# Context attention: VectorE's program for three double batches written out in place of a loop

**Trace summary.** How to read it: one execution, slowest core, us unless ns; L and a number is a source line. 1 busy time by engine, 2 the same in 40 slices (tenths; PEclk the granted TensorE clock), 3 DMA queues, 4 the chain that set the end, 5 groups by cost and what they waited for, 6 DMA issues and landing times.

```text
span 1413.6 us, 23848 instructions
## 1 busy us (share of the span) xinstructions
PE 1356.3 (96%) x8774; PEld 1124.5 (80%) x8774; DVE 988.9 (70%) x1498; ACT 629.6 (45%) x1325; POOL 678.0 (48%) x467
## 2 busy tenths in 40 slices
PE   7999899999999998899999999999999999999998
PEld 4677678768877776799899899999778887766886
DVE  4456666678659998687787787877546777955555
ACT  3534443353333334566666666666324545441000
POOL 3342567758746676431431431500464655625663
PEclk9999999999999999999999999999999999999999
DMA  4121223323233231000000001000231221312231
GB/s 145 51 72 47 61 74 97 90 68 97 82 125 90 89 87 55 11 26 26 1 24 24 1 24 35 19 2 1 63 101 59 76 75 61 90 38 82 90 97 67
DMA packets 30892, 85.63 MB, mean 61 GB/s; under 512 B 3408, under 2 KB 3536, under 8 KB 30544
## 3 DMA queue, kind: packets, MB, share of 16 engines
q1 hardware_dynamic: 30800, 84.43, 19.1%
HBM read 83.37 MB, written 1.05 MB: 60 GB/s over the span
## 4 chain that ended last, share of the span: by engine, by line
PE 78%; DVE 10%; ACT 5%; issue 4%; POOL 2%; DMA 0%; DVEq 0%; ACTq 0%; POOLq 0%
PE psum L867 23%; PE psum L868 21%; PE psum L869 21%; PE psum L1390 4%; DVE part_max L2539 2%; PE psum L895 2%; PE psum L903 1%; ACT expo L1926 1%; DVE sq_sum L2769 1%; DVE q_pair L2119 1%; ACT expo L1921 1%; ACT expo_t L1933 1%; PE psum L1300 1%; POOL wpair L658 1%; PE psum L1583 1%
## 5 line engine op out<-in xcount | busy, mean ns | idle before, releaser
L655 POOL TENSOR_SCALAR wpair<-landing 128x1024 fp32r<-128x1024 f32 (+3 forms) x116 | 108.0, 931 | 393.7 <-PE psum L869 277.3
L658 POOL TENSOR_TENSOR wpair<-landing,wpair 128x1024 fp32r<-128x1024 f32 (+3 forms) x116 | 238.8, 2059 | 9.7
L867 PE MATMUL psum<-xn,wpair 128*128 128x512 f32 (+1 forms) x552 | 214.2, 388 | 4.0 <-POOL wpair L658 2.8
L868 PE MATMUL psum<-xn,wpair 128*128 128x512 f32 (+1 forms) x552 | 209.2, 379 | 0.0
L869 PE MATMUL psum<-xn,wpair 128*128 128x512 f32 (+1 forms) x552 | 208.8, 378 | 0.0
L2119 DVE TENSOR_TENSOR expo_t<-psum,expo_t 128x512 fp32r<-128x512 f32 (+1 forms) x224 | 143.4, 650 | 76.6 <-ACT expo_t L1933 68.7
L1933 ACT CAST expo_t<-psum 128x512 fp32r<-128x512 f32 (+1 forms) x224 | 124.3, 565 | 122.7 <-PE psum L1390 122.7
L867 PE MATMUL psum<-expo_t,kv_pair 128*128 128x256 f32 (+1 forms) x416 | 133.8, 322 | 0.2 <-DVE expo_t L2119 0.2
L1390 PE MATMUL psum<-const,expo 128*128 128x128 f32 (+1 forms) x832 | 127.9, 273 | 4.0 <-DVE expo_t L2119 3.2
L867 PEld LDWEIGHTS psum<-xn,wpair 128*128 128x128 f32 x552 | 104.4, 189 | 29.2 <-issue 3.1
L2539 DVE TENSOR_REDUCE part_max<-psum 128x1 f32<-128x804 f32 x126 | 121.1, 987 | 5.9 <-PE psum L869 3.1
(11 more groups left out here) (318 smaller groups left out, 3281.3 us busy)
## 6 DMA issues: line engine op xcount, KB each, us to landing
landing<-in_weights SPq DMA_DIRECT2D x75, 512.0 KB, 3.5
landing<-in_weights SPq DMA_DIRECT2D x105, 256.0 KB, 2.6
kv<-in_ctx SPq DMA_DIRECT2D x8, 832.0 KB, 4.4
landing<-in_weights SPq DMA_DIRECT2D x15, 320.0 KB, 2.9
rope_k<-in_rope_k SPq DMA_DIRECT2D x1, 1664.0 KB, 7.3
const<-in_constants SPq DMA_DIRECT2D x1, 1184.0 KB, 8.7
x<-in_x SPq DMA_DIRECT2D x4, 256.0 KB, 4.1
out<-x SPq DMA_DIRECT2D x1, 1024.0 KB, 4.3
```

The lines of the kernel that those rows point to most:

```text
L655: pool.tensor_scalar(wpair[:, slot, 0, 0:width], landing[:, slot, 0:width], 1.0, 1.0, ALU.mult, ALU.mult).then_inc(chunk_high, 1)
L658: pool.tensor_tensor(wpair[:, slot, 1, 0:width], landing[:, slot, 0:width], wpair[:, slot, 0, 0:width].bitcast(F32), ALU.subtract).then_in ...
L867: pe.matmul(out, w(0), act(0), start=start, stop=False)
L868: pe.matmul(out, w(0), act(1), start=False, stop=False)
```

**Starting point.**

| what | before |
|---|---|
| median time of 3 runs (lowest to highest) | 1411.98 us (1411.81 to 1415.77) |
| the profiled execution's own time; its span in the profile | 1415.37 us; 1413.6 us |
| busy share of the span: TensorE, VectorE, ScalarE, GpSimd | 96%, 70%, 45%, 48% |
| TensorE busy in 700 to 760 us, in 760 to 820 us | 59.46, 57.67 us of 60 |
| VectorE busy in the same stretches | 48.04, 46.19 us of 60 |
| VectorE idle just before the first subtraction of the second and of the third double batch, put down to "issue" | 2.70, 2.84 us |
| TensorE's longest waits there, for VectorE's low part of the exponentials | 1.26, 1.26 us |
| granted TensorE clock in 640 to 1000 us | 1.00 of full speed |

**Reference program.**

```python
def _L1_xattn_ref(hidden_q, kv_c, Wq, w_kc_q, w_kc_kv, W_qr, W_kr, Wo):
    ...
    kv_r = _apply_rope(kv_c, sin_k[None], cos_k[None])
    q_r = jnp.einsum('bshq,hqr->bhsr', q_big, W_qr)
    k_r = jnp.einsum('bld,hdr->bhlr', kv_r, W_kr)
    scores = jnp.einsum('bhsr,bhlr->bhsl', q_r, k_r)
    attn = jax.nn.softmax(scores, axis=-1)
    ctx_c = jnp.einsum('bhsl,bld->bhsd', attn, kv_r)
    ctx_lat = jnp.einsum('bhsd,hkd->bhsk', ctx_c, w_kc_kv)
    ctx = ctx_lat.transpose(0, 2, 1, 3).reshape(Bv, Sv, H * K)
    return ctx @ Wo.T
```

**Patch.** VectorE's hardware loop over the first three double batches becomes a loop of the program that builds the kernel, so its instructions stand three times in VectorE's code, with constant addresses and constant semaphore counts. The arithmetic, its order and all waits stay; TensorE's and ScalarE's loops stay as they are.

```diff
                 for q in range(2):
                     exp_t_in(0, 0, q, TURN_BANKS[q])
-                with dve.Fori(0, B // 2 - 1) as i:
+                for i in range(B // 2 - 1):
                     units(i, False)
                 units(B // 2 - 1, True)
```

**Outcome.** New time over old: 0.9961, so close to no change.

| what | before | after |
|---|---|---|
| median of 11 runs each (lowest to highest) | 1413.59 us (1411.81 to 1417.51) | 1409.29 us (1407.38 to 1410.49) |
| the profiled execution's own time; its span | 1415.37; 1413.6 us | 1409.20; 1407.4 us |

The ratio of the times is 0.9961, with a 95% interval of 0.9951 to 0.9971. Of 1413.59 us that is 5.5 us, with 4.1 to 6.9 us as the interval. The two medians themselves differ by 4.3 us (their quotient is 0.9970), which lies inside it. Either way it is a small gain, clear of the noise. The first three runs of before had a median of 1411.98 us; eleven have 1413.59 us.

What follows compares the result with a forecast made beforehand. TensorE was taken to bound the context attention, stopping for VectorE at its two loop steps back. Removing them saves 2.04 + 2.35 = 4.4 us: 1412.0 - 4.4 = 1407.6 us, range 1405.3 to 1411.0 us.

Steps and rivals of the forecast that it cites:

- What bounds the stage, and that the steps are on its path: Context attention: TensorE bounds it, busy over 96%; VectorE's two loop steps back, 2.84 and 2.99 us, lie on the path.
- The size: Context attention: removing VectorE's two steps back saves 2.04 and 2.35 us, 4.4 us together.
- The time itself: Whole kernel: 1412.0 - 4.4 = 1407.6 us, range 1405.3 to 1411.0 us.
- The term that was off is the base: Whole kernel before the change: 1412.0 us, from which the 4.4 us gain was subtracted.
- Written-out code costs nothing: VectorE's last double batch: written-out code runs at the loop's inside pace, 52.03 against 51.98 us, and its seam is free.
- The fear: VectorE's three written-out double batches: a 2.84 us instruction wait in each, 1416.1 us; slower by over 0.3% had chance 0.06.
- Register work saves nothing: Within VectorE's units: removing register work gains nothing more, since batches of 51.98 and 52.03 us agree.
- That a step back of VectorE costs about 2.2 us each, and the other engines' are hidden under work: Attention loops: VectorE's steps back cost 2.04 and 2.35 us; ScalarE's and TensorE's stay, hidden under work.

**Why the prediction was right, and where it was not.**

**The main cause.** In the kernel before, VectorE's loop over double batches stood in its program such that its 286 instructions lay in four blocks of 128, as the places of the instruction fetches show (13, 139 and 265 instructions behind the loop's head). At each step back the head had to be fetched again: 2.84 and 2.99 us from the branch to the next instruction, with packets of 8192 bytes on the instruction queue, the first 1.0 us behind the branch. Each pause held up the row maximum and the low parts of the first unit of the next double batch, TensorE stopped 1.26 us and then about 0.25 us for them, and the batch took 2.25 us longer. The change removes both steps back: 4.6 us less at the end of the attention. The number that shows the cause: with the loop kept whole and only its head moved to place 0, which put its body into three blocks of 128, the gaps were 0.29 and 0.27 us and the time 1410.45 us (0.997 of before); with the head moved to place 111 (four blocks of 128) the gaps were 2.93 and 2.73 us and the time 1413.40 us (0.9996). That some gain would come because the pauses vanish was forecast; why they were there was not, and the forecast needed no reason for them, since the change removes both steps.

**What bounds the stage, and that the steps are on its path: right.** The prediction read the two pauses from the chain of waits and TensorE's stops behind them. Both vanished together.

**The size: right.** It took the cost of a step back from the batches with one against the batch that runs out of the loop, 2.04 + 2.35 = 4.4 us. The trace of after shows 2.25 + 2.25 us, and 4.6 us at the end of the attention. The medians differ by 4.3 us, and the ratio of the times gives 5.5 us (4.1 to 6.9). The two profiled spans differ by 6.2 us, and 1.6 us of that is a stretch of half clock in the next stage (0.50 of full speed in 1075.0 to 1077.5 us) that the profiled run of before had and that of after had not. With the clock held equal the gain is of the same size: at a mean granted clock of 0.996, on one chip, the kernel before took 1413.57 us (median of eight runs), and with only the first double batch written out, which left no pause either, 1409.64 us (six runs), 3.9 us less.

**The time itself: 1407.6 us forecast, 1409.29 us measured.** The term that was off is the base. The prediction subtracted from 1412.0 us, the median of three runs, and eleven runs have 1413.59 us. Less 4.4 that is 1409.2 us. That it comes within 0.1 us of the measured time is in part luck, as the eleven runs of before alone spread over 5.7 us.

**Written-out code costs nothing: right.** The fear was one pause of 2.84 us for each double batch of straight code, 1416.1 us in all. After has no such pause: its batches take 51.8 to 52.1 us, against 52.0 us inside the loop of before and in its last double batch.

**Register work saves nothing: right.** With five steps back in a short body and all counts in registers, the kernel took 1409.88 us (0.9969 of before, interval 0.9956 to 0.9981), with the loop written out 0.9961 (0.9951 to 0.9971); the intervals overlap widely.

**That a step back of VectorE costs about 2.2 us each, and the other engines' are hidden under work: wrong as a mechanism.** The sum didn't depend on it, since the change removes both steps, but anything else drawn from it would have failed. With the first double batch alone written out, one step back was left and should have cost 2.2 us; it cost nothing (gap 0.29 us, time 0.9961 of before), as the body had moved by 146 places and now lay in three blocks. And ScalarE's steps back are not hidden, they are cheap: 0.21 and 0.20 us from its branch to its next instruction, in the trace of before and of after alike. The trace of before held a warning: VectorE's two later loops, of 11 and 21 instructions, step back again and again in it with gaps of at most 0.25 us. The prediction took a property of where the code stood for a property of the branch.

**The block's size.** The expectations for the moved heads count in blocks of 256 and of 128. Packets have 8192 bytes, fetches follow each other by 126 to 132 of VectorE's records, and a body that lay in two blocks of 256 but four of 128 (its head at place 111) paid in full, 2.93 and 2.73 us. Of the two sizes it is 128 that fits.

What is left open: whether a body over four blocks always pays, as all three that did had their head within some 18 instructions of a block's end; what announcing the step back would do for a body that is not held; and why some kernels, the one before among them, fell to a lower granted clock more often than the written-out one.

**What to carry to other kernels.**

A pause of "issue" between a loop's branch and its first instruction, with packets on the instruction queue right behind the branch, was here the fetch of the loop's head. It belonged to the place of the loop and not to the loop: one double batch written out ahead of it moved its head by 146 records, and the gap fell from 2.84 and 2.99 us to 0.29 us. A shorter body (gaps of 0.25 to 0.29 us), or a head moved so that the body lay in three blocks of 128 in place of four (0.29 and 0.27 us), removed it as well as writing the loop out did: 0.997 of before for both, against 0.996. Before a price is put on "a step back", compare the gaps behind the branches of all loops in the same trace, of the same engine and of the others. Let more than three runs set the base where the sum is 0.3%, and compare runs at the same granted clock.

**What the runs showed that was not expected.**

- The same 286 instructions had a gap at their step back of 2.7 to 3.0 us or of 0.2 to 0.3 us, by place alone.
- VectorE's instructions came in packets of 8192 bytes. The first step back of the kernel before moved three of them within 5.1 us, at 1.0, 3.5 and 6.0 us behind the branch, and VectorE went on 1.9 us after the first, before the second had come.
- With the head at place 239 the branch over the padding at the loop's entry paid in the same way: 2.9 us to the next instruction, with a packet 1.0 us behind it, and 2.5 us of it reached the end of the first unit.
- Once the body lay in three blocks, nothing more was fetched for it: with the head at place 0 the instruction queue moved no packet from 680 to 800 us, a whole double batch.
- The profiled run of before had one stretch at half clock more than that of after, near 1075 us (0.50 of full speed in 1075.0 to 1077.5 us), worth 1.6 us, in work that is the same in both.
